# Attention sums of two steps side by side in one PSUM bank, and collected rows spread over one step more

## What was changed

The sums of two successive steps stand side by side in PS_PV: the even step multiplies by values in columns 0 to 8 of its 32 (8 values and the one), the odd step by a window of `vv` shifted so that they come to columns 9 to 17, and both accumulate into the same bank. The copy to `pvs`, the turn, the reciprocal and the division are then done once for two steps, at the odd one, over twice as many columns. Heads come out in another order, and the rows of the projection weight are put in that order on the host. Beside it the statistics of the collected rows are taken one step after the blending (STATS = 3), and normalising and closing one step later than before (CLOSE = 4).

```diff
+VCOL = DH + 1
+VW = VCOL + 32
+BLEND, STATS, CLOSE = 2, 3, 4
+def turned(u):
+    n = at(u, "pvT")
+    return None if n is None or n % 2 == 0 else n // 2
...
-    return NJ * b + LAG["c"] <= MOE_AT[b] + 3
+    return NJ * b + LAG["c"] <= MOE_AT[b] + CLOSE
...
-        vv = sb("vv", [P, NT, 32])
+        vv = sb("vv", [P, NT, VW])
-        rden = sb("rden", [P, TT * G])
+        rden = sb("rden", [P, TT * G, 2])
... TensorE
-                    if i == 0 and n > 0:
-                        pe.wait_ge(s["pvs"], n)
+                    if i == PV_ORDER[0] and n % 2 == 0 and n > 0:
+                        pe.wait_ge(s["pvs"], n // 2)
                     pe.wait_ge(s["ex"], n * NU + EX_DONE[i])
+                    v_cols = slice(0, 32) if n % 2 else slice(VCOL, VCOL + 32)
                     for g in range(G):
-                        mm = pe.matmul(ps[32 * g:32 * g + 32, PS_PV, i * P:T], vv[:, (n // NJ) * TT + i, :],
-                                       pp_tile(g, i), start=(i == PV_ORDER[0]), stop=(i == PV_ORDER[-1]))
+                        mm = pe.matmul(ps[32 * g:32 * g + 32, PS_PV, i * P:T], vv[:, (n // NJ) * TT + i, v_cols],
+                                       pp_tile(g, i), start=(n % 2 == 0 and i == PV_ORDER[0]),
+                                       stop=(n % 2 == 1 and i == PV_ORDER[-1]))
...
-                    n = at(u, "pvT")
-                    if n is None:
+                    k = turned(u)
+                    if k is None:
                         return
                     misc_wait(u, "pvT")
-                    pe.wait_ge(s["pvs"], n + 1)
+                    pe.wait_ge(s["pvs"], k + 1)
... ScalarE
-                b = moe(u, 2)
+                b = moe(u, BLEND)
...
-                n = at(u, "pvT")
-                if n is not None:
-                    act.wait_ge(s["pv"], (n + 1) * TT)
-                    if n > 0:
-                        act.wait_ge(s["pvT_ps"], n)
+                k = turned(u)
+                if k is not None:
+                    act.wait_ge(s["pv"], 2 * (k + 1) * TT)
+                    if k > 0:
+                        act.wait_ge(s["pvT_ps"], k)
                     copy(pvs[:, :], ps[:, PS_PV, :]).then_inc(s["pvs"], 1)
-                fb = moe(u, 3)
+                fb = moe(u, CLOSE)
... VectorE
-                mb = moe(u, 2)
+                mb, tb = moe(u, BLEND), moe(u, STATS)
                 for w in range(4, 8):
                     reduce(w)
                     if mb is not None:
...
+                    if tb is not None:
+                        i = w - 4
+                        dve.wait_ge(s["m1"], tb * TT + i + 1)
+                        dve.bn_stats(fst[:, tb % 2, i, :], mix[:, tb % 2, bass.ts(i, D)]).then_inc(s["fst"], 1)
...
                 for w in range(8, 12):
                     reduce(w)
-                    if mb is not None:
+                    if tb is not None:
                         i = w - 8
-                        dve.wait_ge(s["m1"], mb * TT + i + 1)
-                        dve.bn_stats(fst[:, mb % 2, i, :], mix[:, mb % 2, bass.ts(i, D)]).then_inc(s["fst"], 1)
+                        dve.wait_ge(s["fst"], tb * TT + i + 1)
+                        if tb >= 2:
+                            dve.wait_ge(s["fve"], tb - 1)
+                        dve.bn_aggr(fmv[:, tb % 2, i, :], fst[:, tb % 2, i, :]).then_inc(s["fmv"], 1)
...
-                if mb is not None:
-                    dve.wait_ge(s["fst"], (mb + 1) * TT)
-                    if mb >= 2:
-                        dve.wait_ge(s["fve"], mb - 1)
-                    for i in range(TT):
-                        t = dve.bn_aggr(fmv[:, mb % 2, i, :], fst[:, mb % 2, i, :])
-                    t.then_inc(s["fmv"], 1)
-                n = at(u, "pvT")
-                if n is not None:
-                    dve.wait_ge(s["pvT_ps"], n + 1)
-                    sums = misc.rearrange("p (n c) -> p n c", c=32)
-                    dve.reciprocal(rden[:, :].rearrange("p (n a) -> p n a", a=1), sums[:, :, DH:DH + 1]).then_inc(s["rden"], 1)
+                k = turned(u)
+                if k is not None:
+                    dve.wait_ge(s["pvT_ps"], k + 1)
+                    both = misc.rearrange("p (n c) -> p n c", c=32)[:, :, 0:2 * VCOL].rearrange("p n (a c) -> p n a c", a=2)
+                    dve.reciprocal(rden[:, :, :].rearrange("p n (a c) -> p n a c", c=1), both[:, :, :, DH:VCOL])\
+                        .then_inc(s["rden"], 1)
...
                     dve.tensor_tensor(
-                        y[:, b % 2, :, j * G * DH:(j + 1) * G * DH].rearrange("p i (g c) -> p i g c", g=G),
+                        y[:, b % 2, :, half * (D // 2):(half + 1) * (D // 2)].rearrange("p i (g a c) -> p i g a c", g=G, a=2),
...
                         ALU.mult).then_inc(s["y"], 1)
... GpSimd
-            pool.memset(vv[:, :, DH:DH + 1], 1.0).then_inc(s["vone"], 1)
+            pool.memset(vv[:, :, VCOL + DH:VCOL + VCOL], 1.0).then_inc(s["vone"], 1)
...
-                b = moe(u, 3)
+                b = moe(u, CLOSE)
                 if b is not None:
                     deviation(b)
...
-            pool.tensor_tensor(vv[:, :, 0:DH], lv[:, :, 0, E:RC], lv[:, :, 1, E:RC], ALU.add).then_inc(s["v"], 1)
+            pool.tensor_tensor(vv[:, :, VCOL:VCOL + DH], lv[:, :, 0, E:RC], lv[:, :, 1, E:RC], ALU.add).then_inc(s["v"], 1)
```

More of the change, by code:

```diff
@@ L75 @@
 EXP_UNITS = (((0, 0),), ((1, 0), (3, T - P)), ((2, 0),))
+VCOL = DH + 1
+VW = VCOL + 32
+NPAIR = NSTEP // 2
 NU = G * len(UNITS)
@@ L317, in misc_freed @@
                     continue
-                n = at(pu, what)
+                n = turned(pu) if what == "pvT" else at(pu, what)
                 if n is None:
@@ L406, in step @@
                 for b in range(NB):
-                    if u == max(NJ * b + LAG["c"], MOE_AT[b] + 3) + 1 or \
-                            u == STEPS - 1 and max(NJ * b + LAG["c"], MOE_AT[b] + 3) + 1 >= STEPS:
+                    if u == max(NJ * b + LAG["c"], MOE_AT[b] + CLOSE) + 1 or \
+                            u == STEPS - 1 and max(NJ * b + LAG["c"], MOE_AT[b] + CLOSE) + 1 >= STEPS:
                         sp.wait_ge(s["xo"], b + 1)
@@ L1019, in step @@
                     dve.tensor_tensor(nmhl[:, n_mx % 2, G * TT:], nm[:, :], high.bitcast(F32), ALU.subtract).then_inc(s["nm"], 1)
-                if mb is not None:
-                    dve.wait_ge(s["fst"], (mb + 1) * TT)
-                    if mb >= 2:
-                        dve.wait_ge(s["fve"], mb - 1)
-                    for i in range(TT):
-                        t = dve.bn_aggr(fmv[:, mb % 2, i, :], fst[:, mb % 2, i, :])
-                    t.then_inc(s["fmv"], 1)
-                n = at(u, "pvT")
-                if n is not None:
-                    dve.wait_ge(s["pvT_ps"], n + 1)
-                    sums = misc.rearrange("p (n c) -> p n c", c=32)
-                    dve.reciprocal(rden[:, :].rearrange("p (n a) -> p n a", a=1), sums[:, :, DH:DH + 1]).then_inc(s["rden"], 1)
-                    dve.wait_ge(s["rden"], n + 1)
-                    b, j = n // NJ, n % NJ
-                    if j == 0 and b >= 2:
+                k = turned(u)
[4 more added lines that the diff above has]
+                        .then_inc(s["rden"], 1)
+                    dve.wait_ge(s["rden"], k + 1)
+                    b, half = k // 2, k % 2
+                    if half == 0 and b >= 2:
                         dve.wait_ge(s["yT_ps"], b - 1)
                     dve.tensor_tensor(
-                        y[:, b % 2, :, j * G * DH:(j + 1) * G * DH].rearrange("p i (g c) -> p i g c", g=G),
-                        misc.rearrange("p (i g c) -> p i g c", i=TT, g=G)[:, :, :, 0:DH],
-                        rden[:, :].rearrange("p (i g a) -> p i g a", i=TT, a=1).to_broadcast([P, TT, G, DH]),
+                        y[:, b % 2, :, half * (D // 2):(half + 1) * (D // 2)].rearrange("p i (g a c) -> p i g a c", g=G, a=2),
+                        both.rearrange("p (i g) a c -> p i g a c", i=TT)[:, :, :, :, 0:DH],
+                        rden[:, :, :].rearrange("p (i g) (a c) -> p i g a c", i=TT, c=1).to_broadcast([P, TT, G, 2, DH]),
                         ALU.mult).then_inc(s["y"], 1)
@@ L1116, in deviation @@
             def deviation(b):
-                pool.wait_ge(s["fmv"], b + 1)
+                pool.wait_ge(s["fmv"], (b + 1) * TT)
                 if b >= 2:
@@ L1242 @@
     wpk = _np.concatenate([_np.asarray(inputs["L0_ffn_W1"]), w2, b2, b1], axis=2).reshape(E * P, WROW)
+    heads = _np.arange(H).reshape(NJ // 2, 2, G).transpose(0, 2, 1).reshape(-1)
+    data = dict(inputs)
+    data["L0_attn_Wc_proj"] = _np.asarray(inputs["L0_attn_Wc_proj"]).reshape(H, DH, D)[heads].reshape(D, D)
     nc = _bacc.Bacc("TRN2", target_bir_lowering=False, num_devices=1)
     arrays, args = {}, []
-    for name, a in [(n, inputs[n]) for n in _INS] + [("const", const), ("wpk", wpk)]:
+    for name, a in [(n, data[n]) for n in _INS] + [("const", const), ("wpk", wpk)]:
```

## The computation

```python
xn = layernorm(x)
# attention
latent = xn @ Wc_down
q = (latent @ Wq_up).reshape(16, 512, 16, 8)
k, v = split(latent @ Wkv_up)                 # (16, 512, 8) each, one for all heads
att = softmax(causal(einsum("bthd,bsd->bhts", q, k) / sqrt(8)))
attn = einsum("bhts,bsd->bthd", att, v).reshape(16, 512, 128) @ Wc_proj
# experts
w = softmax(xn @ Wg + bg); the top 2 of each row, scaled to sum 1 -> cw
ffn = sum over e of cw[:, e] * (gelu(xn @ W1[e] + b1[e]) @ W2[e] + b2[e])
out = x + attn + layernorm(ffn) * gamma + beta
```

## Baseline

| | before |
|---|---|
| time, median of 3 runs | 997.12 us (993.18 to 1001.55) |
| the profiled execution | 1001.99 us, span 1000.1 us |
| TensorE matmul busy | 930.6 us (93%) |
| VectorE busy | 673.5 us (67%) |
| ScalarE busy | 620.0 us (62%) |
| GpSimd busy | 502.3 us (50%) |
| mean granted TensorE clock | 0.974 |

### Profiler output for the unedited kernel

The page is one execution under the profiler, slowest core; times in us unless marked ns, Lnnn a source line. Parts: engine busy times, 40 slices in busy tenths (PEclk is TensorE's granted clock), DMA queues, the critical chain, the costliest instruction groups (busy, mean ns, idle before and its releaser), DMA issues. The chain is left out here.

```text
span 1000.1 us, 22768 instructions
## 1 busy us (share of the span) xinstructions
PE 930.6 (93%) x7517; PEld 602.7 (60%) x7517; DVE 673.5 (67%) x2890; ACT 620.0 (62%) x1434; POOL 502.3 (50%) x550
## 2 busy tenths in 40 slices
PE   4957899999999899999999999999998999998997
PEld 3854344555555599999998887544454554454444
DVE  7858888889888522222222224899998899988891
ACT  2422466877777644444444445878887778777775
POOL 7861137677777322222222222467757577755652
PEclk9999888999999999999999999999999899999899
DMA  9676323433433467677777774643334234323110
GB/s 250 221 274 234 141 71 113 127 120 106 140 118 123 162 206 227 225 235 222 230 229 223 219 218 153 172 113 90 100 94 122 69 106 112 105 84 90 56 45 23
DMA packets 95476, 149.20 MB, mean 149 GB/s; under 512 B 11968, under 2 KB 57216, under 8 KB 95360
## 3 DMA queue, kind: packets, MB, share of 16 engines
q1 hardware_dynamic: 74640, 79.62, 26.5%
q0 software_dynamic: 20720, 68.13, 21.5%
HBM read 93.97 MB, written 52.69 MB: 147 GB/s over the span
## 5 line engine op out<-in xcount | busy, mean ns | idle before, releaser
L982 DVE CUSTOM_DVE_ANT_0 masked<-later,ps 128x128 bf16<-128x128 f32 (+3 forms) x1024 | 441.8, 482 | 58.7 <-PE ps L540 53.0
L705 ACT ACTIVATE pp<-ps 128x512 f32<-128x512 f32 (+1 forms) x768 | 372.1, 532 | 155.6 <-PE ps L567 147.9
L540 PE MATMUL ps<-kt,qs 32*128 32x128 f32 (+3 forms) x1024 | 231.9, 415 | 27.7 <-DVE nm L982 23.3
L556 PE MATMUL ps<-qs,kt 32*128 32x384 f32 (+3 forms) x1024 | 245.6, 395 | 8.5 <-ACT pp L705 8.3
L540 PEld LDWEIGHTS ps<-kt,qs 32*128 32x128 f32 x1024 | 116.3, 191 | 205.0 <-DVE nm L982 135.0
L691 ACT ACTIVATE hb<-ps,wt 128x256 f32<-128x256 f32 x284 | 121.8, 474 | 144.9 <-PE ps L492 144.9
L588 PE MATMUL ps<-pp,vv 128*32 128x512 f32 (+3 forms) x2048 | 197.2, 459 | 0.0
L1096 POOL DMA_INDIRECT wt<-in_wpk_dram,widx x71 | 67.3, 948 | 206.4 <-DVE yo L956 205.3
L1112 POOL DMA_INDIRECT gy<-xs,slots x128 | 124.7, 974 | 49.1 <-issue 32.8
L1089 POOL DMA_INDIRECT xs<-xr,slots x128 | 124.5, 972 | 37.4 <-issue 37.4
L556 PEld LDWEIGHTS ps<-qs,kt 32*128 32x128 f32 x1024 | 128.3, 190 | 20.1 <-ACT pp L705 15.7
(11 more groups left out here) (127 smaller groups left out, 948.4 us busy)
## 6 DMA issues: line engine op xcount, KB each, us to landing
qs<-qd SPq DMA_DIRECT2D x64, 256.0 KB
xs<-zt POOLq DMA_DIRECT2D x16, 568.0 KB, 6.6
xg<-xs SPq DMA_DIRECT2D x71, 128.0 KB, 2.2
xs<-yo SPq DMA_DIRECT2D x71, 128.0 KB, 1.7
xr<-in_L_attn_x_dram SPq DMA_DIRECT2D x32, 256.0 KB, 5.0
xhl<-xt SPq DMA_DIRECT2D x16, 512.0 KB, 3.2
xa<-xhl SPq DMA_DIRECT2D x16, 512.0 KB
qd<-qh SPq DMA_DIRECT2D x32, 256.0 KB
```

The source lines that it names most:

```text
L540: t = pe.matmul(ps[:, bank, first:first + cols], qs[r, n_mx % 4, bass.ts(i, P)], kt[r, kb, 0:cols], start=(first == 0), stop=True, skip_gr ...
L556: pe.matmul(ps[:, bank, first:first + T - i * P], kt[r, kb, bass.ts(i, P)], qs[r, n_ex % 4, i * P:T], start=(first == 0), stop=False, skip ...
L705: act.activation(pp[:, g, PP_AT[c]:PP_AT[c] + cols], ps[:, PS_EX + w % RING, 0:cols], ACT.Exp, scale=SCALE)\
L982: r = dve.tensor_tensor_reduce(out=masked[:, w % RING, part], in0=later[:, T - (i + 1) * P:T], in1=ps[:, PS_MX + w % RING, part], scale=-1 ...
```

## Timing with the edit

The edit cost 0.62% of the run time.

The changed kernel takes 1004.47 us (median of 20 runs, 998.72 to 1013.72) against 998.17 us for the kernel before (20 runs, 990.53 to 1005.41): 1.0062 times as long, 95% interval 1.0039 to 1.0084. It is a little slower, where 982 us were forecast.

A forecast was written before the change was run, and what follows sets the result against it. TensorE was taken to set the pace ahead of the experts, with VectorE and ScalarE close; late, TensorE's longest waits were for VectorE's maxima. 7 us ahead plus 8 us late made 15 us: 982 us, range 968 to 994 us.

The forecast's parts named there:

- TensorE sets the pace, so 12 turns less save 7 us ahead of the experts: Attention steps ahead of the experts: TensorE busy 224.0 of 230 us; about 12 pairs save it 7 us, nearly all on the path.
- Spreading VectorE's 2.9 us over two steps saves up to 20 us late, 8 of them net: Late steps: statistics move one step on, halving VectorE's 2.9 us; up to 20 us over 36 steps, 8 us taken.
- Closing meets blending on ScalarE: Late, 14 steps: ScalarE gets 3.7 us together; if not caught, 29 us lost against 15 saved, 1011 us; slower 0.06.

## Looking back

### Why the prediction was wrong

**The outcome and its main cause.** The change was forecast 15 us faster, 982 us, and takes 1004.47 us, 1.0062 times as long as before (1.0039 to 1.0084). The main cause is the order of work on GpSimd. Closing one step later puts a batch's closing, which also waits for ScalarE's normalising, ahead of the second half of the gathers for the next blending. The gathers come late, ScalarE stands for them (13.6 us in the late steps against 6.7 before), and TensorE then stands for ScalarE. The granted clock is lower too, 0.91 from 620 to 960 us against 0.96 before; that the waits lower it is the likely reading, but no run shows it by itself. With GpSimd's closing alone moved one step further on, the changed kernel took 990.9 us, 0.9888 of the time before (0.9825 to 0.9952): 1.7% less than without that move. In the kernel without the paired sums the same move took the spread from a ratio of 1.002 (0.9982 to 1.0058) to 0.9834 (0.978 to 0.9889). The rest of the miss is for the most part the 7 us counted ahead of the experts, of which about 1 us came.

**"TensorE sets the pace, so 12 turns less save 7 us ahead of the experts": this step failed.** A turn is the four transposes of a step's sums on TensorE, 0.60 us. 16 steps went from 140.25 to 139.54 us, 0.09 us per pair of steps instead of 0.58, so the 12 pairs are worth about 1 us. With the sums paired and nothing else changed the 16 steps took 139.47 us, and with four transposes without a reader put back at every step that lost its turn 139.46 us. So the turn was not on the path. What the step follows is VectorE: with those transposes in, so that TensorE does the same in every step, a step behind a division on VectorE takes 8.95 us and one without 8.48 us, where the kernel before, which divides half as much in each, has 8.77 us. As the division for two steps takes 0.77 us where two of the old take 1.06, little is left to gain. The prediction had read the pace from a busy time of 224 us in 230. The Trainium skill, in "Trainium Kernel Development and Optimization", section Performance Expectations, calls matmul busy time "a bad metric for how close a kernel is to roofline, because matmuls are pipelined". This case's trace agrees: with the sums paired, the steps from 200 to 320 us show TensorE busy for 119.8 of 120 us, and four transposes, 0.6 us together, still fit into every second step without lengthening it.

**"Spreading VectorE's 2.9 us over two steps saves up to 20 us late, 8 of them net": this term came out as a loss.** In the profiles the last 35 steps that take maxima took 358.6 us in the changed kernel and 348.2 us before. A gain of the forecast's kind exists: the kernel before with the collected rows spread in this way and GpSimd's closing one step later still, behind the gathers, took 987.06 us, 1.7% less than before, and its last 35 steps 335.5 us. But that run also shortened ScalarE's waits for the gathers from 6.7 to 2.9 us, and no run moves the closing without the statistics, so how much of the 1.7% the spread of VectorE's work made is not shown. As the change had it, with the closing ahead of the gathers, all of it was given back.

**"Closing meets blending on ScalarE": the danger was seen at the wrong engine.** The prediction held it to be ScalarE's 3.7 us of blending and normalising in one step that could make the change slower, 1011 us. The run that moved only GpSimd's closing kept that load as it is and was 1.1% faster than the kernel before. With ScalarE's normalising moved on as well, so that the two loads mostly part, the kernel took 993.88 us, no less than the 990.9 us with the closing alone. That GpSimd runs in program order too, and what the later closing would push behind itself, was left out of the sum without a reason.

**The clock was not in the sum.** Averaged over the runs the granted clock was 0.955 after the change and 0.976 in 24 later runs of the kernel before. Within the runs of each of these two kernels the time rose by about 4 us (4.3 before and 3.7 after) for each hundredth that the mean clock fell. By that, 0.021 is an estimated 8 to 9 us, more than the 6.3 us by which the medians differ. This comes from the scatter of the runs, not from a run with a fixed clock, and it does not carry over from kernel to kernel: transposes without a reader raised the clock by 0.007 and 0.009, and the times stayed. So it is not shown that the changed kernel would be the faster one at the same clock. The Trainium skill, in "TensorE: Matmul & The Clock Gate", section "HAM oscillation — how this bites in real kernels", describes waits of TensorE for DMA that take the clock down, so that the work behind them starts slow. The trace agrees in the order of events only: behind a step in which ScalarE stood 2.03 us for gathers, the stretches of 5 us show 0.61 and 0.70 of the clock after 1.00. TensorE's matmuls stood for 0.53 us at the longest between 697 and 716 us, and what made the clock fall there is not shown.

**What stays open.** The paired sums seem a loss of 0.4 to 0.5%: alone 1.004 (1.000 to 1.008); 1.0062 with the spread against 1.002 without them; 0.9888 against 0.9834 with GpSimd's closing moved. No single one of these differences is sure, all three have one sign, and in all three the clock is lower with the pairing (0.960 against 0.976, 0.955 against 0.965, 0.969 against 0.979). With transposes without a reader in the steps that lost their turn the clock was 0.967 with the pairing alone and 0.964 in the changed kernel, so a part of its fall goes with the missing work. The times did not fall with it (1.004 and 1.0057), so what the loss is made of is not settled.

### What to carry to other kernels

When a stage is moved by a step in a software pipeline, go through every in-order engine that takes part in it, the idle one above all, and see what the moved work now stands ahead of: here GpSimd, half idle, held back the gathers of the next batch. Before counting work taken off the busiest engine as time, see whether that engine waits for another at the end of the same step; adding work of the same size there is a cheap test. And compare the granted clock over several runs along with the times: it fell from 0.976 to 0.955 here, and with GpSimd's closing moved behind the gathers it was 0.969.

### What the runs showed of the hardware

A good part of the scatter between runs of one kernel goes with the clock: over its runs the changed kernel went from 998.72 us at a mean of 0.973 to 1009.75 us at 0.946. Four transposes in every second step, 0.6 us on TensorE, cost no time at full clock, though the profile shows TensorE busy for 119.8 of 120 us without them: 16 steps took 139.46 us with them and 139.47 us without. The two levels of the clock are seen in single stretches of the changed kernel (bounds and length in us; busy us and instructions of TensorE's matmuls, its weight loads, VectorE, ScalarE and GpSimd; granted clock, DMA share, GB/s):

```profile
815.00:820.00 5.00, 5.00 (x34) 3.21 (x38) 3.63 (x13) 3.58 (x8) 0.98 (x2) 0.50 0.10 30
...
825.00:830.00 5.00, 5.00 (x50) 2.30 (x50) 5.00 (x24) 4.51 (x11) 3.94 (x5) 1.00 0.36 97
```

At 1.2 GHz TensorE is busy throughout and gets through 34 matmuls in 5 us; at 2.4 GHz it gets through 50.
